# Adding a local-attention mask with two products on 64-row halves and a selection matrix

## The diff under test

The mask matrix has only 32 different rows for most of its 128 queries, so 64 partitions can hold all of its rows. The matrix `pick` (128x128, once on each half of the partitions) selects for each query one of the 64 mask rows of that half. The mask of the even heads is now written by a product over partitions 0 to 63, that of the odd heads by one over partitions 64 to 127, each with 64 rows by 128 columns of weights and 512 columns of mask, as before. For the first tile of a layer, whose first 32 queries have no window before them, the rows 32 to 63 of each half hold the mask of those queries. `pick` is loaded by one more DMA behind that of the mask and cast to bf16 by one more VectorE instruction, both once. Everything else is as it was.

```diff
@@ tables
     ok = (i <= c) & (c <= i + WIN)
-    first = ok & ~((np.arange(P)[:, None] < WIN) & (c < WIN))
+    own = np.arange(P)[:, None] % (2 * WIN) >= WIN
+    first = ok & ~(own & (c < WIN))
     mask = np.stack([np.where(first, 0.0, NEG), np.where(ok, 0.0, NEG)], 1)
     ident = np.eye(P)
+    query, row = np.arange(P)[None, :], np.arange(P)[:, None] % (2 * WIN)
+    pick = np.where(query < WIN, row == query + WIN, row == query % WIN)
@@ memory
-    m.mask_bf = sb(ctx, "mask_bf", [P, 2, NP, 2 * WIN], BF16)
+    m.mask_bf, m.pick_bf = sb(ctx, "mask_bf", [P, 2, NP, 2 * WIN], BF16), sb(ctx, "pick_bf", [P, P], BF16)
@@ sync_b
     e.dma_start(m.lnb[:, 0:4 * WIN], d["mask"].rearrange("p a b -> p (a b)")).then_inc(s["ld_mask"], 16)
+    e.dma_start(m.lnb[:, 4 * WIN:4 * WIN + P], d["pick"]).then_inc(s["ld_mask"], 16)
@@ vector_b
     wait_part_a(w, s)
-    w.wait_ge(s["ld_mask"], 16)
+    w.wait_ge(s["ld_mask"], 32)
+    e.tensor_copy(m.pick_bf[:, :], m.lnb[:, 4 * WIN:4 * WIN + P]).then_inc(s["mask"], 1)
     e.tensor_copy(m.mask_bf[:, :, :, :], m.lnb[:, 0:4 * WIN].rearrange("p (a b) -> p a b", a=2).unsqueeze(2).to_broadcast(
         [P, 2, NP, 2 * WIN])).then_inc(s["mask"], 1)
@@ tensor_b, score
-        mk = m.mask_bf[:, 0 if u % NT == 0 else 1, :, :]
+        first = 0 if u % NT == 0 else 1
...
-        w.wait_ge(s["mask"], 1)
+        w.wait_ge(s["mask"], 2)
         banks.wait_free(w, "score", u)
         for par in range(2):
-            e.matmul(bank[:, par, :, :], m.ident_bf[:, :], mk, start=True, stop=False, skip_group_check=True)
+            r = slice(DH * par, DH * (par + 1))
+            e.matmul(bank[:, par, :, :], m.pick_bf[r, :], m.mask_bf[r, first, :, :], start=True, stop=False, skip_group_check=True)
```

More of the change, by code:

```diff
@@ L57, in tables @@
     ok = (i <= c) & (c <= i + WIN)
-    first = ok & ~((np.arange(P)[:, None] < WIN) & (c < WIN))
+    own = np.arange(P)[:, None] % (2 * WIN) >= WIN
+    first = ok & ~(own & (c < WIN))
     mask = np.stack([np.where(first, 0.0, NEG), np.where(ok, 0.0, NEG)], 1)
     ident = np.eye(P)
+    query, row = np.arange(P)[None, :], np.arange(P)[:, None] % (2 * WIN)
+    pick = np.where(query < WIN, row == query + WIN, row == query % WIN)
     f = lambda a: np.ascontiguousarray(a, dtype=np.float32)
-    return {"rot": f(rot), "carry": f(carry), "mask": f(mask), "ident": f(ident)}
+    return {"rot": f(rot), "carry": f(carry), "mask": f(mask), "ident": f(ident), "pick": f(pick)}
 END = DEPTH * NT
```

## The computation

```python
def local_attention(q, k, v):
    b, h, n, d = q.shape              # 1, 16 heads, 2048, 64
    w = WINDOW                        # 32
    nw = n // w
    ...
    bk2, bv2 = (look(bk), look(bv))   # own window and the one before
    ...
    mask = (it < jb) | (it > jb + w) | (jb == -1)
    sim = jnp.einsum('bhwie,bhwje->bhwij', bq, bk2) * QK_SCALE
    sim = jnp.where(mask, -jnp.finfo(sim.dtype).max, sim)
    attn = jax.nn.softmax(sim, -1)
    out = jnp.einsum('bhwij,bhwje->bhwie', attn, bv2)
```

## Baseline

| | before |
|---|---|
| time, median of 3 runs | 2342.61 us |
| the profiled execution's own time | 2346.82 us |
| its span | 2345.0 us |
| PE busy, share of the span | 2147.4 us, 92% |
| DVE busy | 1979.2 us, 84% |
| ACT busy | 1775.8 us, 76% |
| POOL busy | 1308.6 us, 56% |
| mean granted TensorE clock | 0.962 |

### One profiled run, no edit

One profiled execution on the slowest core, in us unless ns is written; L12 is line 12 of the kernel. 1 busy time (PEld: TensorE's weight loads), 2 busy tenths in 40 slices (PEclk: granted clock), 3 DMA queues, 4 the chain that ended last, 5 costly groups with the idle time before them and its releaser, 6 DMA issues. The chain is left out here.

```text
span 2345.0 us, 82133 instructions
## 1 busy us (share of the span) xinstructions
PE 2147.4 (92%) x34457; PEld 1320.3 (56%) x34457; DVE 1979.2 (84%) x2378; ACT 1775.8 (76%) x4234; POOL 1308.6 (56%) x1084
## 2 busy tenths in 40 slices
PE   5999999999996789999998999999999998999985
PEld 2122222222222677777767777777777777777763
DVE  7999999999962889888988899887888888888863
ACT  3388888888885778787787788786878887777862
POOL 4211111110102888787777788786777777777850
PEclk8699999999998999999999999999999999999987
DMA  2322232222111232433334343433343332433331
GB/s 44 93 67 81 64 84 69 79 66 62 44 67 40 63 87 74 130 99 85 93 94 114 89 110 75 126 92 86 78 126 87 93 88 73 128 81 95 83 85 32
DMA packets 167702, 194.84 MB, mean 83 GB/s; under 512 B 87398, under 2 KB 107364, under 8 KB 167332
## 3 DMA queue, kind: packets, MB, share of 16 engines
q1 hardware_dynamic: 167076, 189.59, 30.9%
q10 hardware_dynamic: 256, 0.00, 0.0%
HBM read 56.91 MB, written 25.42 MB: 35 GB/s over the span
## 5 line engine op out<-in xcount | busy, mean ns | idle before, releaser
L978 DVE TENSOR_REDUCE mx<-S_ps 128x1 f32<-128x1024 f32 x512 | 601.5, 1219 | 25.2 <-PE S_ps L1260 19.5
L725 ACT ACTIVATE PT<-E_ps 128x512 f32<-128x512 f32 x1024 | 533.6, 602 | 101.5 <-PE E_ps L1269 99.0
L641 POOL TENSOR_TENSOR tc<-tc,ts 128x1024 f32<-128x1024 f32 x192 | 463.0, 2411 | 30.0 <-DVE ts L1040 29.7
L649 POOL TENSOR_TENSOR tc<-tc,rs 128x1024 f32<-128x1024 f32 x192 | 362.5, 1909 | 13.7
L1260 PE MATMUL S_ps<-KS,QS 48*128 48x512 bf16 x1024 | 320.9, 400 | 10.3 <-DVE mx L978 4.7
L795 ACT ACTIVATE pr<-B_ps,mxB 128x64 f32<-128x64 f32 x1536 | 325.0, 371 | 0.4 <-DVE mxB L1059 0.4
L1269 PE MATMUL E_ps<-QS,KS 64*128 64x512 bf16 x1024 | 317.1, 383 | 7.4 <-ACT PT L725 5.2
L583 POOL CAST w_cut_b<-w_raw_b 128x512 fp32r<-128x512 f32 (+1 forms) x48 | 27.6, 576 | 511.7 <-DMA w_raw_b<-in_Wqkv 380.0
L603 POOL TENSOR_TENSOR pr<-pr,mxB 128x1024 f32<-128x1024 f32 x96 | 184.0, 1917 | 203.0 <-DVE mxB L1073 202.9
L1306 PE MATMUL B_ps<-w_qkv,x_cut 128*128 128x512 f32 x576 | 263.7, 458 | 24.0 <-POOL x_cut L596 9.2
L1277 PE MATMUL O_ps<-PT,va 128*32 128x512 f32 x2048 | 273.7, 606 | 0.0
(11 more groups left out here) (178 smaller groups left out, 4101.0 us busy)
## 6 DMA issues: line engine op xcount, KB each, us to landing
xy<-pc SPq DMA_DIRECT2D x768, 64.0 KB, 2.3
vs<-v SPq DMA_DIRECT2D x96, 384.0 KB, 3.7
Wqkv_cut<-w_cut_b SPq DMA_DIRECT2D x72, 256.0 KB, 2.4
w_qkv<-Wqkv_cut SPq DMA_DIRECT2D x36, 512.0 KB, 7.2
rot<-in_rot SPq DMA_DIRECT2D x96, 128.0 KB, 2.6
vs<-v SPq DMA_DIRECT2D x96, 128.0 KB, 3.7
w_raw_b<-in_Wqkv SPq DMA_DIRECT2D x36, 256.0 KB, 3.0
W_cut<-w_cut_b SPq DMA_DIRECT2D x24, 170.5 KB, 2.5
```

The costliest lines, as they stand in the source:

```text
L641: e.tensor_tensor(tc[:, :], tc[:, :], m.ts[i][:, :], ALU.add).then_inc(s[f"rot{n}"], 1)
L649: e.tensor_tensor(tc, tc, m.rs[u % 2][2][:, i * H:(i + 1) * H].unsqueeze(2).to_broadcast([P, H, DH]), ALU.mult).then_inc(s[f"{n}_scaled"], 1)
L725: e.activation(m.PT[n % NPT][:, :], turns.bank("probs", n)[:, :], ACT.Exp).then_inc(turns.sem("probs", n), 1)
L978: e.tensor_reduce(m.mx[h % 2][:, i, hf:hf + 1], m.S_ps[n % 2][:, :, :], AX.XY, ALU.max).then_inc(s["sc_max"], 1)
```

## Timing with the edit

Change in run time: -0.48%.

| | before | after |
|---|---|---|
| time, median of 20 runs | 2348.44 us | 2337.95 us |
| lowest to highest | 2335.71 to 2356.78 us | 2322.21 to 2348.06 us |
| ratio, 95% interval | | 0.9952 (0.9935 to 0.997) |
| the profiled execution's own time | 2346.82 us | 2337.85 us |
| its span | 2345.0 us | 2336.0 us |

By the ratio the kernel became 0.48% faster, 11.3 us of 2348.4; the two medians lie 10.5 us apart. The page of the kernel after: the busy times, and the shares in 40 slices of the span.

The account below looks back on a forecast made before the run. TensorE was taken to set the pace where the change acts. Overlapping mask products save 14 to 21 us over 96 tiles; 18 us less 4 us lost to waits is 14 us, giving 2328.5 us, range 2319 to 2343 us.

Parts of the forecast that it names:

- TensorE sets the pace, so its time counts: Between 900 and 2200 us TensorE is busy 1216 of 1300 us; a stretch it no longer needs should shorten the turn.
- The halves overlap, because the scores' halves do: Per tile, the second mask product starts a few tens of ns after the first, saving 0.15 to 0.22 us.
- The change of tile shape moves ahead of the mask rather than vanishing: Between mask and scores, the 0.05 to 0.09 us change to smaller weight tiles moves ahead of the mask, saving nothing.
- A quarter is lost, as the kernel waits elsewhere: Waits before values products (40.2 us) and for k_T before the mask (6.5 us) absorb 4 of 18 us.
- Setup costs under 1 us: The added load and cast of the selection matrix happen once and cost under 1 us.
- The strongest way to the other side: Mask streams don't overlap, both writing all 128 PSUM partitions; an extra shape change costs 0.09 us per tile, ending at 2351.5 us.

## Looking back

### Why the prediction was nearly right, and which step was off

Forecast were 14.1 us less (2342.6 to 2328.5 us, range 2319 to 2343); measured are 11.3 us less, a ratio of 0.9952 (0.9935 to 0.997), and a median of 2337.95 us.

The main cause of the gain is that the two mask products of a tile, one on partitions 0 to 63 and the other on 64 to 127, run at the same time. They start 4 ns apart where they started 218 ns apart, and from the first of them to the first score it takes 0.32 us instead of 0.52. With full-row products put back and the new matrix still loaded, the kernel took 9.4 us more in the mean than the half-row kernel on the same chip (2351.2 and 2341.8 us, 12 runs each, the matrix allocated last in the second). With both products on one half of the partitions, the mask again took 0.53 us; the kernel took 6.6 us (± 1.5) more than the changed one when both are set to the same mean granted clock, and 3.6 us (± 2.3) more in the plain means.

**TensorE sets the pace, so its time counts: held, but not one for one.** With the pair issued twice, TensorE had 21 us more to do and the kernel took 14.2 us more at equal clock (2351.4 against 2340.4 us in the medians), two thirds.

**The halves overlap, because the scores' halves do: held.** The argument was that 128 score instructions of about 53 ns took 1.41 us, more than four at once with four column groups. (53 ns fits the traces: a float32 instruction of 512 columns takes 0.43 us there, five of them 2.15, so one of 64 columns takes 54 ns.) The forecast was 0.15 to 0.22 us per tile; the trace has 0.20 us, and 20.1 us over 96 tiles (51.3 to 31.2 us). The Trainium skill, page "TensorE: Matmul & The Clock Gate", section "Why this matters for your kernels", states the same for products on distinct row groups, with starts within 4 ns; this case's trace agrees, with 4 ns in the median.

**"The change of tile shape moves ahead of the mask rather than vanishing": this is the step that failed.** The forecast had one change of shape per tile before and after. There are two now. The 0.1 us behind the mask stays, because the mask's 64 by 128 is still not the scores' 64 by 32 (0.32 us less 0.22 us of stream), and a second one of 0.09 us has come ahead of it: behind a down product the mask starts 523 ns after the last product instead of 428, behind an up product 329 ns instead of 233. With the mask cut into the scores' shape the first score came 0.23 us after the mask instead of 0.32, which shows that the one behind is such a change. The term was missing in the sum. It is 4.8 us over the 96 tiles, not 9: about half of the tiles pay it, and in 41, behind a projection, TensorE waits for k_T or v ahead of the mask anyway (515 ns in the median in both traces). The Trainium skill says of it, page "TensorEngine Tiling (Array Packing)", section "Key Properties", that changing the mode, and not just the tile, drains the TensorE. The number came out close in part by luck: the sum took 18 us for the overlap where the trace has 20.1, which makes up for 2 of the missing 4.8.

**A quarter is lost, as the kernel waits elsewhere: near in size, not shown in kind.** TensorE's net saving is 20.1 - 4.8 = 15.3 us, and 11.3 us arrived, so 4 us did not, as many as forecast. The 11.3 us is less sure than this sounds: its interval reaches from 7 to 15 us. The runs with full rows against half rows on one chip give 9.7 us (± 1.5) at equal clock, and single traces give 15.7 us between the first and the last mask product. The traces don't show waits for other engines that hold the missing 4 us. The forecast took it from 40.2 us that TensorE stood before values products, read as a wait behind which a shorter mask brings nothing. But no engine ended that idle time: all of it ended 1.15 to 1.65 us after a packet of instructions had landed, so it is the loading of TensorE's own instruction list, which the last section shows.

**Setup costs under 1 us: held, as far as the traces can tell.** The first mask product starts at 765.9 us, before at 766.4; in other traces of the half-row kernel it starts at 766.7 and 767.7.

**The strongest way to the other side, no overlap and an extra change of shape, 9 us slower:** the extra change came, the missing overlap did not. With both products on one half, and so without the overlap and with the extra change, the kernel did not become slower than before; its ratio was 0.9987 (0.9958 to 1.0015). So this way was priced too high too.

The absolute time missed by more than the difference did. The three runs of before had a median of 2342.6 us, the twenty had 2348.4; 0.9952 of the first would be 2331.4 us.

What stays open: why taking back the overlap alone cost 6.6 us and the pair twice 14.2 us, though both put the first score 0.53 us behind the mask; and why the mask in the scores' shape, which frees another 0.09 us per tile, was no faster (2342.0 against 2340.4 us). The traces have a lead. The stalls for instruction loading between the first and the last mask product sum to 46.4 us with both products on one half, the least of all, to 53.8 us with the pair twice, to 66.3 us in the scores' shape, the most of all, and to 50.0, 60.5 and 60.7 us in the three traces with the half-row pair. Without these stalls, that stretch took 1433 to 1443 us with the half-row pair, 1441 in the scores' shape, 1454 with both products on one half, 1456 with the pair twice and 1449 to 1460 in the four with full rows. By this, the overlap alone is worth about 16 us, and where the loading stalls fall decides how much of it is seen. With one trace for most kernels this is a lead, and not shown.

### What to carry to other kernels

Two products that need no more than 64 rows each, and write different PSUM banks as here, cost one if they stand on the two halves of the partitions, even with 128 weight columns and 512 columns of stream (0.32 us to the next product instead of 0.52); a constant with few different rows can be brought into that form by a selection matrix. Count the changes of tile shape on both sides of the new products, each about 0.1 us here, and look, product by product, whether a wait already stands there that hides them. Do not count TensorE's net saving in full. What a doubled piece of work at the same place adds is a guide, but a rough one: here 14.2 of 21 us arrived, and 6.6 of 21 when the overlap was taken back.

### What the runs showed of the hardware

Most of this kernel's scatter goes with its granted clock. The kernel before took 2329.03 us at a mean granted clock of 0.967 and 2360.96 us at 0.954, on the same chip, and the line through all runs has 1.86 us for each 0.001. The runs do not show which way the cause goes: TensorE is also less busy where the clock is lower, 40.8 of 69.0 us at 0.79 in the tail of the kernel before, and 1396.9 of 1509.6 us at 0.98 in its layers. The profile's granted clock has only two levels in a stretch, full and half (2.4 and 1.2 GHz). Between the last mask product and the end it was 0.79 in the mean in the trace of before and 0.73 in that of after, which goes with the 8.3 us by which that tail was longer.

Dense runs of small products stall in their midst with nothing awaited of another engine. The timeline of the changed kernel inside the values products of one tile:

```profile
1497.25 0.30 PE L1375 MATMUL B_ps<-xy,v 64*64 64x32 f32 x8
1497.37 0.22 PE L1375 MATMUL B_ps<-xy,vs 64*64 64x32 f32 x1
1498.94 0.26 PE L1375 MATMUL B_ps<-xy,vs 64*64 64x32 f32 x4 [1.35 <-issue]
```

The program has no wait between these products, and TensorE stood for 1.35 us. The stalls go by the place in the instruction list. Counted in product instructions from the first mask product, TensorE stands idle at 427, 1825, 2078 and 2332 in the traces of before and of the changed kernel (from 0.1 to 2.0 us): distances of 1398, 253 and 254, close to multiples of 127. In the trace of before all 40 stalls over 0.25 us inside the scores and values come 45 to 48 after a multiple of 127, as 427 is 3 times 127 and 46 more, and in that of after 31 of 32. Two more mask products per tile move the work but not the grid: with the pair issued twice, instruction 4237 is one of a projection and no longer one of the values, and TensorE stood before it for 5.50 us, where it had stood for 3.57 and 3.21 us before and after.

The DMA queue that carries instructions shows what they wait for. The page of either kernel has its line:

```profile
q8 instruction: 271, 4.44, 0.8%
```

That is 271 packets of 16 KB. The stall shown above ended 1.38 us after such a packet had landed (1497.56 us). So did the others: in the trace of before all 40 stalls ended 1.15 to 1.65 us after one, in that of after 31 of 32, while a moment taken at random has one that far behind it in 8% of the cases. So TensorE runs out of instructions and waits for the next block of its list; nothing else in the traces keeps this time. Between the first and the last mask product such stalls (idle times over 0.125 us ahead of any product, with no semaphore that ended them, and 1.15 to 1.65 us behind such a packet) sum to 56.3 us in the trace of before, and to 50.0 and 60.5 us in two of the changed kernel: several times what this change was about, and about 10 us apart between two executions of the same kernel.
